# Quantised layer: the second bias by a one-row matmul, and grid passes, last Gelu and results divided anew over the engines

## The chip, the cores and the metric

The kernel runs on one core of a Trainium2 chip. The metric is the device time of one execution in microseconds (us), the median of several runs.

## The reference, cut to what matters

A first layer (a gated feed-forward and a mixture of experts) and an adapter come first. The change touches only the last step, a feed-forward whose inputs are quantised per tensor:

```
def _quant_per_tensor(x):
    scale = jnp.maximum(jnp.max(jnp.abs(x)), MIN_RANGE) / QP      # QP = 127
    return (_ste_round(x / scale), scale)

def _qlinear(x2d, w, b):
    xq, sx = _quant_per_tensor(x2d)
    wq, sw = _quant_per_tensor(w)
    out = jnp.matmul(xq, wq.T) + b[None, :]
    return out * (sw * sx)

h = _qlinear(x.reshape(-1, D), w1, b1)      # 2048 x 256 -> 2048 x 1024
h = jax.nn.gelu(h, approximate=False)
o = _qlinear(h, w2, b2)                     # 2048 x 1024 -> 2048 x 256
x = x + o
```

The scale of the hidden values needs the maximum over all of them, so nothing of the second product can start before the whole first product and its Gelu are done.

## The kernel before, in words

The last block of the kernel (lines 1355 to 1490) does this step. The tokens, 2048 of them, are columns (`TOK`) in the first product and rows, 16 tiles of 128 (`NT`), in the second. The hidden width of 1024 is 8 chunks `f` of 128. Engines wait for each other by semaphores alone, and each engine takes its own list of instructions in order.

Front. VectorE takes the maximum of the input, TensorE turns it (`turn_max`, L950), VectorE takes the top of the row, TensorE spreads it over 128 partitions by a matmul with one row (`spread_max`, L955), and VectorE makes the step and its inverse (L943 to L945). While they do this TensorE keeps busy with matmuls of ones (`keep_warm`, L160): 12 here, 8 and 10 around the second scale. VectorE brings the input to the grid, four chunks of 512 columns (L1415: multiply, add a large constant that rounds); ScalarE subtracts the constant and writes bf16 (L1387). Then VectorE makes the scale `s1` and the scaled first bias (L1416, L1417), which the first Gelu waits for.

First product. For each chunk `f` TensorE does 8 matmuls of 512 columns (L1460) into one half of PSUM, `halves[f % 2]`. ScalarE reads all 2048 columns in one Gelu (L1396); in the first and last chunk it reads two halves of 1024 (L1399). VectorE takes the maximum of each piece (L1422), then the top of all (L1425), and the exchange of `turn_max` and `spread_max` follows for the hidden scale.

Grid passes. VectorE brings each hidden chunk to the grid (L1430). The constant is subtracted by ScalarE for chunks 1, 3, 5, 6 (`act_chunks`, L1404) and by VectorE for 0, 2, 4, 7 (L1435). After chunk 1 VectorE makes `s2` and the scaled second bias `b2s` (L1437, L1438), and GpSimd then adds `b2s` to the residual rows `X`, 8 adds of 128x512 (L1380).

Second product and results. TensorE does chunks 0 to 5 for all 16 tiles, 16 matmuls of 256 columns a chunk (L1477), and chunks 6 and 7 batch by batch, so that the 8 batches come ready one after the other. VectorE makes `bank * s2 + X` for each of them (L1443), and SyncE stores it (L1372). `pR`, the bank of the scale exchange, is the bank of tiles 14 and 15. `b2_sb` holds the second bias on all partitions.

Of the kernel before, what the change touches and what calls it, by code (L numbers as in the profile page):

```python
# [16 lines left out]
P = 128  # L17
F32, F16, BF16, I32 = mybir.dt.float32, mybir.dt.float16, mybir.dt.bfloat16, mybir.dt.int32
ALU = mybir.AluOpType
ACT = mybir.ActivationFunctionType  # L20
# [35 lines left out]
def build(nc, x, xT, itokA, itokC, Wi0, Wi1, Wo, sWi0, sWi1, sWo, g0, g1T, gamma0, beta0, routerT, guT, dnT,  # L56
# [23 lines left out]
    with ExitStack() as ctx:  # L80
# [837 lines left out]
        mvv = mv_all[:, :].rearrange("p (n s) -> p n s", s=2)  # L918
        rstd_all = sb("rstd_all", [P, 2 * NT])
        nmr_all = rstd_all[:, NT:]  # L920
        amax = sb("amax", [P, 2 * NB + 2])
        spread = sb("spread", [P, 64])

        wmax, wtop, wdiag, wall = spread[:, 0:2], spread[0:2, 2:3], spread[0:2, 4:6], spread[:, 6:8]
# [266 lines left out]
        x3q = big[:, o:o + KD * TOK // 2].bitcast(BF16).rearrange("p (k n) -> p k n", k=KD)  # L1191
        x3T = xt_area[:, :].bitcast(F32).rearrange("p (k n) -> p k n", k=KD)
        hq = ffn_area[:, 0:FC * TOK].bitcast(BF16).rearrange("p (f n) -> p f n", f=FC)
        b2s = bet[:, :]

        rows_used, t2_done, t2c_done, m1_done, relu_done, m2_done, pre_done, pre_link = (sem(n) for n in (
            "rows_used", "t2_done", "t2c_done", "m1_done", "relu_done", "m2_done", "pre_done", "pre_link"))
# [6 lines left out]
        with nc.Block() as blk:  # L1204
# [101 lines left out]
            def _(pe):  # L1306
                pe.wait_ge(one_row, 1)
                keep_warm(pe, pM, 12)
                for step in range(-1, NB + 3):
# [33 lines left out]
                    if 0 <= b < NB:  # L1343
# [3 lines left out]
                        for t in range(TB):  # L1347
# [9 lines left out]
        d_link, xt_rdy, xt_dn, xd_rdy, xd_dn = (sem(n) for n in ("d_link", "xt_rdy", "xt_dn", "xd_rdy", "xd_dn"))  # L1357
        s1_done, r1_done, q1_done, mm1_done, g_done = (sem(n) for n in (
            "s1_done", "r1_done", "q1_done", "mm1_done", "g_done"))
        ht_rdy, ht_dn, hd_rdy, hd_dn, b2_done, z_done, rh_done, qh_act, qh_dve, acc_done, o_done, out_stored = (  # L1360
            sem(n) for n in ("ht_rdy", "ht_dn", "hd_rdy", "hd_dn", "b2_done", "z_done", "rh_done",
                             "qh_act", "qh_dve", "acc_done", "o_done", "out_stored"))
        act_chunks = [1, 3, 5, 6]
        acc = [halves[t // 8][:, (t % 8) // 2, (t % 2) * D:(t % 2 + 1) * D] for t in range(NT)]

        with nc.Block() as blk:  # L1366
            @blk.sync
            def _(sp):
                o_rows = out.rearrange("b (t p) d -> p b t d", p=P)
                for b in range(NB):  # L1370
                    sp.wait_ge(o_done, b + 1)
                    sp.dma_start(o_rows[:, b], X3[:, b * TB:(b + 1) * TB, :]).then_inc(out_stored, 16)  # L1372
                sp.wait_ge(out_stored, 16 * NB)

            @blk.gpsimd
            def _(pool):
                pool.wait_ge(b2_done, 1)
                for b in range(NB):
                    xb = X[:, b * TB:(b + 1) * TB, :]
                    nc.gpsimd.tensor_tensor(xb, xb, b2s.unsqueeze(1).to_broadcast([P, TB, D]), ALU.add).then_inc(z_done, 1)  # L1380

            @blk.scalar
            def _(act):
                nc.scalar.activation(tiny[:, 52:53], iota_p[:, :], ACT.Gelu)
                for c in range(NCH):
                    act.wait_ge(r1_done, c + 1)
                    nc.scalar.activation(x3q[:, :, c * CH:(c + 1) * CH], x3T[:, :, c * CH:(c + 1) * CH], ACT.Copy,  # L1387
                                         bias=-MAGIC).then_inc(q1_done, 1)
                act.wait_ge(s1_done, 1)
                for f in range(FC):  # L1390
                    for c in range(2):
                        act.wait_ge(mm1_done, 2 * f + c + 1)
                        if f not in (0, FC - 1):
                            if c == 0:
                                continue
                            nc.scalar.activation(h_all[:, f, :], halves[f % 2][:, :, :].rearrange("p b n -> p (b n)"),  # L1396
                                                 ACT.Gelu, bias=b1s[:, f:f + 1], scale=s1).then_inc(g_done, 2)
                        else:
                            nc.scalar.activation(h_all[:, f, c * TOK // 2:(c + 1) * TOK // 2],  # L1399
                                                 halves[f % 2][:, 2 * c:2 * c + 2, :].rearrange("p b n -> p (b n)"),  # L1400
                                                 ACT.Gelu, bias=b1s[:, f:f + 1], scale=s1).then_inc(g_done, 1)
                for n, f in enumerate(act_chunks):
                    act.wait_ge(rh_done, f + 1)
                    nc.scalar.activation(hq[:, f, :], h_all[:, f, :], ACT.Copy, bias=-MAGIC).then_inc(qh_act, 1)  # L1404

            @blk.vector
            def _(dve):
                v = nc.vector
                lk = linker(dve, d_link)
                v.tensor_reduce(xmax, amax[:, 0:NB], AX, ALU.max).then_inc(xt_rdy, 1)  # L1410
                top_of(dve, lk, pR, 1, xtop[0:1], xdiag[0:1], xt_dn, xd_rdy)
                step_of(dve, lk, pR, 1, xall, xstep, xinv, xd_dn)
                for c in range(NCH):
                    xc = x3T[:, :, c * CH:(c + 1) * CH]
                    v.tensor_scalar(xc, xc, xinv, MAGIC, ALU.mult, ALU.add).then_inc(r1_done, 1)  # L1415
                lk(v.tensor_tensor(s1, xstep, wstep[:, 0:1], ALU.mult))  # L1416
                v.tensor_scalar(b1s, b1_sb, s1, None, ALU.mult).then_inc(s1_done, 1)  # L1417
                parts = [(f, c, TOK // 2) for f in (0, FC - 1) for c in range(2)]
                parts[2:2] = [(f, 0, TOK) for f in range(1, FC - 1)]
                for n, (f, c, size) in enumerate(parts):  # L1420
                    dve.wait_ge(g_done, 2 * f + c + 1 + (size == TOK))
                    last = v.tensor_reduce(amax[:, NB + n:NB + n + 1], h_all[:, f, c * size:(c + 1) * size], AX,  # L1422
                                           ALU.max, apply_absolute_value=True)
                lk(last)
                v.tensor_reduce(hmax, amax[:, NB:NB + len(parts)], AX, ALU.max).then_inc(ht_rdy, 1)  # L1425
                top_of(dve, lk, pR, 1, htop[0:1], hdiag[0:1], ht_dn, hd_rdy)
                step_of(dve, lk, pR, 1, hall, hstep, hinv, hd_dn)

                def to_grid(f):
                    v.tensor_scalar(h_all[:, f, :], h_all[:, f, :], hinv, MAGIC, ALU.mult, ALU.add).then_inc(rh_done, 1)  # L1430
                for f in range(FC):
                    to_grid(f)
                    if f not in act_chunks:
                        dve.wait_ge(rh_done, f + 1)
                        v.tensor_scalar(hq[:, f, :], h_all[:, f, :], MAGIC, None, ALU.subtract).then_inc(qh_dve, 1)  # L1435
                    if f == 1:
                        lk(v.tensor_tensor(s2, hstep, wstep[:, 1:2], ALU.mult))  # L1437
                        v.tensor_scalar(b2s, b2_sb, s2, None, ALU.mult).then_inc(b2_done, 1)  # L1438
                for b in range(NB):
                    dve.wait_ge(acc_done, b + 1)  # L1440
                    dve.wait_ge(z_done, b + 1)
                    bank = halves[b // 4][:, b % 4, :].rearrange("p (t d) -> p t d", t=TB)
                    v.scalar_tensor_tensor(X3[:, b * TB:(b + 1) * TB, :], bank, s2, X[:, b * TB:(b + 1) * TB, :],  # L1443
                                           ALU.mult, ALU.add).then_inc(o_done, 1)

            @blk.tensor
            def _(pe):
                turn_max(pe, xmax, pR, 1, xt_rdy, xt_dn)
                spread_max(pe, xdiag[0:1], pR, 1, xd_rdy, xd_dn)
                keep_warm(pe, pL[1], 12)  # L1450
                for f in range(FC):
                    if f >= 2:
                        pe.wait_ge(g_done, 2 * (f - 1))
                    for c in range(NCH):
                        if f == 0:
                            pe.wait_ge(q1_done, c + 1)
                        if f == 1 and c == 0:
                            pe.wait_ge(d_link, 3)
                        for k in range(KD):
                            last = nc.tensor.matmul(halves[f % 2][:, c, :], w1q[:, k, f * P:(f + 1) * P],  # L1460
                                                    x3q[:, k, c * CH:(c + 1) * CH], start=(k == 0), stop=(k == KD - 1))
                        if c % 2:
                            last.then_inc(mm1_done, 1)
                pe.wait_ge(g_done, 2 * FC)
                keep_warm(pe, pL[1], 8)
                turn_max(pe, hmax, pR, 1, ht_rdy, ht_dn)
                spread_max(pe, hdiag[0:1], pR, 1, hd_rdy, hd_dn)
                keep_warm(pe, pL[1], 10)
                def ready(f):
                    if f in act_chunks:  # L1470
                        pe.wait_ge(qh_act, act_chunks.index(f) + 1)
# [3 lines left out]
                def second(t, f):  # L1475

                    return nc.tensor.matmul(acc[t], hq[:, f, t * P:(t + 1) * P], w2q[f // 4][:, f % 4, :],  # L1477
                                            start=(f == 0 and t % 2 == 0), stop=(f == FC - 1 and t % 2 == 1),
                                            skip_group_check=True)
                for f in range(FC - 2):  # L1480
                    ready(f)
                    for t in range(NT):
                        second(t, f)
                for f in range(FC - 2, FC):
# [42 lines left out]
```

## Time and profile before

| | us |
|---|---|
| runs | 655.92, 656.46, 652.99 |
| median | 655.92 |
| span of the profiled execution | 651.3 |
| TensorE busy | 584.2 |
| VectorE busy | 439.3 |
| ScalarE busy | 279.5 |
| GpSimd busy | 178.3 |

The profile is of one execution; it gives its span, from the first to the last instruction, and no time of its own beside it. Times inside are counted from the start of the span. The block that the change touches begins at about 588.7 us. PE is TensorE, PEld its weight loads, DVE VectorE, ACT ScalarE, POOL GpSimd, SPq the queue of SyncE that issues the stores. PEclk is the granted clock of TensorE: 1.00 is 2.4 GHz and 0.50 is 1.2 GHz; a value between them is a stretch with both. Busy times of neighbours on one engine can overlap by some 0.1 us, since the next instruction begins while the last one ends.

### The profile page before, as it was taken

To read this page: it belongs to the slowest core of one execution; us is meant where nothing else is said; L and a number is where in the kernel's file an instruction comes from. 1 tells how busy PE (TensorE), PEld (TensorE's weight loads), DVE (VectorE), ACT (ScalarE), POOL (GpSimd) and SP (SyncE) were. 2 spreads that over 40 slices of the span, in tenths; PEclk is the share of its full clock that TensorE was granted. 3 is DMA by queue.
4 is the path that set the end of the run, shared out by engine and by line. 5 is a ranking of instruction groups with operands and counts; after the bars stand their busy time and mean duration, and the time that the engine had idled before them with its cause. 6 is when DMAs were issued, how large, how long until landed. Compare 5 with 4: busy or idle time off the path is not lost. (4 is left out here: it accounts for less than half of the span.)

```text
span 651.3 us, 13090 instructions
## 1 busy us (share of the span) xinstructions
PE 584.2 (90%) x4269; PEld 424.5 (65%) x4270; DVE 439.3 (67%) x737; ACT 279.5 (43%) x401; POOL 178.3 (27%) x252
## 2 busy tenths in 40 slices
PE   5888989999999999998877998999999995987674
PEld 3777778878788888877445565666666663553253
DVE  2867796969688796968575453454444663795997
ACT  2665563535455454545010332333333332387622
POOL 1000120302112120302202344555555542640073
PEclk8999999999999999999699999999999999897988
DMA  8655254453625454451201238211111213500003
GB/s 271 235 190 202 74 180 130 162 177 104 208 62 201 133 193 125 148 177 48 64 1 29 62 87 282 92 57 56 56 56 56 64 42 105 178 1 1 0 1 129
DMA packets 51132, 72.31 MB, mean 111 GB/s; under 512 B 9061, under 2 KB 41189, under 8 KB 51110
## 3 DMA queue, kind: packets, MB, share of 16 engines
q1 hardware_dynamic: 47366, 61.79, 29.4%
q0 software_dynamic: 3744, 10.23, 4.9%
q8 instruction: 14, 0.23, 0.1%
q14 instruction: 8, 0.07, 0.0%
HBM read 60.60 MB, written 11.40 MB: 111 GB/s over the span
## 5 line engine op out<-in xcount | busy, mean ns | idle before, releaser
L586 PE MATMUL psum_half<-xt_area,ffn_area 128*128 (+1 forms) x512 | 140.3, 274 | 6.0 <-DVE ffn_area L445 4.3
L588 PE MATMUL psum_half<-xt_area,ffn_area 128*128 (+1 forms) x512 | 140.1, 274 | 0.0
L587 PE MATMUL psum_half<-xt_area,ffn_area 128*128 (+1 forms) x512 | 140.1, 274 | 0.0
L541 DVE SCALAR_TENSOR_TENSOR ffn_area<-stage,ffn_area 128x1024 f16<-128x1024 f32 x48 | 64.7, 1363 | 33.1 <-ACT ffn_area L424 33.1
L607 PE MATMUL psum_half<-ffn_area,hid_hl 128*128 128x256 f16 x256 | 69.9, 273 | 10.6 <-DVE E_out L451 7.3
L411 ACT ACTIVATE gelu_g<-psum_half 128x512 f32<-128x512 f32 x64 | 38.1, 595 | 82.3 <-PE psum_half L588 82.3
L610 PE MATMUL psum_half<-ffn_area,hid_hl 128*128 128x256 f16 x256 | 69.8, 273 | 0.0
L609 PE MATMUL psum_half<-ffn_area,hid_hl 128*128 128x256 f16 x256 | 69.8, 273 | 0.0
L1074 DVE SCALAR_TENSOR_TENSOR hid<-psum_half,xb_sb,gelu_g 128x512 f32<-128x512 f32 x39 | 29.3, 751 | 52.2 <-PE psum_half L1130 52.1
L424 ACT ACTIVATE ffn_area<-stage 128x1024 f16<-128x1024 f32 x48 | 49.5, 1050 | 32.0 <-DMA stage<-in_Wo 28.5
L1128 PE MATMUL psum_half<-moe_area,S_out 128*128 x156 | 59.2, 379 | 1.0 <-DVE S_out L1059 1.0
L586 PEld LDWEIGHTS psum_half<-xt_area,ffn_area 128*128 128x128 f16 x512 | 50.8, 99 | 13.3 <-DVE ffn_area L445 5.1
L519 DVE SCALAR_TENSOR_TENSOR hid<-psum_half,gelu_g 128x512 f32<-128x512 f32 x64 | 44.1, 689 | 22.7 <-ACT gelu_g L411 20.6
L978 POOL DMA_INDIRECT moe_rows<-ffn_area,xb_sb x39 | 39.7, 1017 | 71.8 <-DVE ffn_area L1067 62.7
L160 PE MATMUL psum_half<-ones_h 128*128 128x512 bf16 x162 | 46.4, 450 | 14.3 <-PEq L958 5.6
L1129 PE MATMUL psum_half<-moe_area,S_out 128*128 x156 | 59.1, 379 | 0.0
L1130 PE MATMUL psum_half<-moe_area,S_out 128*128 x156 | 59.1, 379 | 0.0
L588 PEld LDWEIGHTS psum_half<-xt_area,ffn_area 128*128 128x128 f16 x512 | 50.3, 98 | 6.0
L587 PEld LDWEIGHTS psum_half<-xt_area,ffn_area 128*128 128x128 f16 x512 | 50.3, 98 | 5.8
L375 POOL TENSOR_TENSOR tiny<-tiny 1x2 f32<-1x2 f32 x8 | 5.5, 690 | 177.2 <-DVE tiny L464 177.2
L428 ACT ACTIVATE hid_hl<-hid 128x512 f16<-128x512 f32 x64 | 40.0, 626 | 29.5 <-DVE hid L519 20.7
L529 DVE TENSOR_TENSOR hid_hl<-hid,hid_hl 128x512 f16<-128x512 f32 x64 | 48.3, 754 | 1.9 <-ACT hid_hl L428 1.6
(211 smaller groups left out, 1127.8 us busy)
## 6 DMA issues: line engine op xcount, KB each, us to landing
stage<-in_Wi SPq DMA_DIRECT2D x16, 1024.0 KB, 4.9
stage<-in_guT SPq DMA_DIRECT2D x8, 1024.0 KB, 4.9
stage<-in_Wo SPq DMA_DIRECT2D x8, 1024.0 KB, 5.9
stage<-in_dnT SPq DMA_DIRECT2D x8, 512.0 KB, 3.5
ffn_area<-moe_rows SPq DMA_DIRECT2D x16, 256.0 KB, 3.7
moe_area<-in_xT SPq DMA_DIRECT2D x8, 256.0 KB, 4.8
moe_area<-in_sWi SPq DMA_DIRECT2D x4, 512.0 KB, 7.8
xb_sb<-in_x SPq DMA_DIRECT2D x8, 256.0 KB, 2.7
```

The source lines that it names most:

```text
L424: nc.scalar.activation(hi, src, ACT.Copy, scale=scale).then_inc(conv_hi, 1)
L529: nc.vector.tensor_tensor(hid_hl[:, q, 1], hid[:, :, :], hid_hl[:, q, 0], ALU.subtract).then_inc(hl_done, 1)
L541: nc.vector.scalar_tensor_tensor(flat3(lo), src, scale, flat3(hi), ALU.mult, ALU.subtract).then_inc(conv_lo, 1)
L586: nc.tensor.matmul(o, wh[:, k, f], XTh[:, k, tok], start=(k == 0), stop=False)
L587: nc.tensor.matmul(o, wh[:, k, f], XTl[:, k, tok], start=False, stop=False)
L588: last = nc.tensor.matmul(o, wl[:, k, f], XTh[:, k, tok], start=False, stop=(k == KD - 1))
L607: nc.tensor.matmul(pD[:, t, 0:D], hh, woh[:, f, :], start=(p % PAIRS == 0 and c == 0), stop=False)
L609: nc.tensor.matmul(pD[:, t, 0:D], hh, wol[:, f, :], start=False, stop=False)
L610: last = nc.tensor.matmul(pD[:, t, 0:D], hl, woh[:, f, :], start=False, stop=(p % PAIRS == PAIRS - 1 and c == 1))
L1128: nc.tensor.matmul(bank[:, :], xgT[:, 0, k, :], wh, start=(k == 0), stop=False)
L1129: nc.tensor.matmul(bank[:, :], xgT[:, 1, k, :], wh, start=False, stop=False)
L1130: last = nc.tensor.matmul(bank[:, :], xgT[:, 0, k, :], wl, start=False, stop=(k == KD - 1))
```

## The change

The second bias is no longer scaled and added to `X` by VectorE and GpSimd. TensorE adds it unscaled to each accumulator by a float32 matmul of one row (`add_bias`: a row of ones times the row of the bias), which now opens the accumulation; the 16 of them stand where the second and third group of warm-up matmuls stood, and before the second product's first chunk. The first group is 6 matmuls instead of 12. VectorE takes the last two of the four input chunks off the grid. ScalarE takes hidden chunks 1 to 6 off the grid, VectorE 0 and 7. The second half of the last Gelu is two pieces of 512. Of the results, batches 1 and 4 are made by ScalarE (`bank * s2`) and GpSimd (`+ X`), the other six by VectorE, and the stores go in the order 0, 2, 3, 1, 5, 6, 4, 7.

```diff
-        act_chunks = [1, 3, 5, 6]
+        act_chunks = [1, 2, 3, 4, 5, 6]
+        BY_POOL = [1, 4]
+        BY_DVE = [0, 2, 3, 5, 6, 7]
+        STORE_ORDER = [0, 2, 3, 1, 5, 6, 4, 7]
...
             def _(sp):
-                for b in range(NB):
-                    sp.wait_ge(o_done, b + 1)
+                for b in STORE_ORDER:
+                    if b in BY_POOL:
+                        sp.wait_ge(o_pool, BY_POOL.index(b) + 1)
+                    else:
+                        sp.wait_ge(o_done, BY_DVE.index(b) + 1)
                     sp.dma_start(o_rows[:, b], X3[:, b * TB:(b + 1) * TB, :]).then_inc(out_stored, 16)
...
             def _(pool):
-                pool.wait_ge(b2_done, 1)
-                for b in range(NB):
-                    xb = X[:, b * TB:(b + 1) * TB, :]
-                    nc.gpsimd.tensor_tensor(xb, xb, b2s.unsqueeze(1).to_broadcast([P, TB, D]), ALU.add).then_inc(z_done, 1)
+                for b in BY_POOL:
+                    pool.wait_ge(sc_done, BY_POOL.index(b) + 1)
+                    xb = X3[:, b * TB:(b + 1) * TB, :]
+                    nc.gpsimd.tensor_tensor(xb, xb, X[:, b * TB:(b + 1) * TB, :], ALU.add).then_inc(o_pool, 1)
...
             def _(act):
-                for c in range(NCH):
+                for c in range(NCH // 2):
                     act.wait_ge(r1_done, c + 1)
...
+                        elif f == FC - 1 and c == 1:
+                            for d in range(2, 4):
+                                nc.scalar.activation(h_all[:, f, d * CH:(d + 1) * CH], halves[f % 2][:, d, :], ACT.Gelu,
+                                                     bias=b1s[:, f:f + 1], scale=s1).then_inc(g_done, 1)
...
+                act.wait_ge(s2_done, 1)
+                for b in BY_POOL:
+                    act.wait_ge(acc_done, b + 1)
+                    bank = halves[b // 4][:, b % 4, :].rearrange("p (t d) -> p t d", t=TB)
+                    nc.scalar.activation(X3[:, b * TB:(b + 1) * TB, :], bank, ACT.Copy, scale=s2).then_inc(sc_done, 1)
...
             def _(dve):
+                for c in range(NCH // 2, NCH):
+                    dve.wait_ge(r1_done, c + 1)
+                    v.tensor_scalar(x3q[:, :, c * CH:(c + 1) * CH], x3T[:, :, c * CH:(c + 1) * CH], MAGIC, None,
+                                    ALU.subtract).then_inc(q1_dve, 1)
                 lk(v.tensor_tensor(s1, xstep, wstep[:, 0:1], ALU.mult))
                 v.tensor_scalar(b1s, b1_sb, s1, None, ALU.mult).then_inc(s1_done, 1)
-                parts = [(f, c, TOK // 2) for f in (0, FC - 1) for c in range(2)]
-                parts[2:2] = [(f, 0, TOK) for f in range(1, FC - 1)]
+                parts = [(0, 0, 2, 1), (0, 2, 4, 2)] + [(f, 0, 4, 2 * f + 2) for f in range(1, FC - 1)]
+                parts += [(FC - 1, 0, 2, 2 * FC - 1), (FC - 1, 2, 3, 2 * FC), (FC - 1, 3, 4, 2 * FC + 1)]
...
                     if f == 1:
-                        lk(v.tensor_tensor(s2, hstep, wstep[:, 1:2], ALU.mult))
-                        v.tensor_scalar(b2s, b2_sb, s2, None, ALU.mult).then_inc(b2_done, 1)
-                for b in range(NB):
+                        v.tensor_tensor(s2, hstep, wstep[:, 1:2], ALU.mult).then_inc(s2_done, 1)
+                for b in BY_DVE:
                     dve.wait_ge(acc_done, b + 1)
-                    dve.wait_ge(z_done, b + 1)
+                    dve.wait_ge(s2_done, 1)
...
             def _(pe):
-                keep_warm(pe, pL[1], 12)
+                keep_warm(pe, pL[1], 6)
...
-                        if f == 0:
+                        if f == 0 and c < NCH // 2:
                             pe.wait_ge(q1_done, c + 1)
+                        if f == 0 and c >= NCH // 2:
+                            pe.wait_ge(q1_dve, c - NCH // 2 + 1)
...
-                pe.wait_ge(g_done, 2 * FC)
-                keep_warm(pe, pL[1], 8)
+                def add_bias(tiles):
+                    for t in tiles:
+                        nc.tensor.matmul(acc[t], ones[0:1, :], b2_sb[0:1, :], start=(t % 2 == 0), stop=False,
+                                         skip_group_check=True)
+                pe.wait_ge(g_done, 2 * FC + 1)
+                add_bias(range(6))
                 turn_max(pe, hmax, pR, 1, ht_rdy, ht_dn)
+                add_bias(range(6, 8))
                 spread_max(pe, hdiag[0:1], pR, 1, hd_rdy, hd_dn)
-                keep_warm(pe, pL[1], 10)
+                add_bias(range(8, NT - 2))
...
-                                            start=(f == 0 and t % 2 == 0), stop=(f == FC - 1 and t % 2 == 1),
+                                            start=False, stop=(f == FC - 1 and t % 2 == 1),
                                             skip_group_check=True)
                 for f in range(FC - 2):
                     ready(f)
+                    if f == 0:
+                        add_bias(range(NT - 2, NT))
```

## Rows read from the trace of the kernel before

**Rows 1.** The chain of waits from 588 us: start, us, engine, tile, line.
```profile
590.54 4.92 PE psum_half L160 x12
595.46 3.47 PE psum_half L1460 x16
...
599.03 2.07 ACT moe_area L1396
...
601.12 15.51 DVE amax L1422 x8
...
618.75 1.30 DVE moe_area L1430
...
641.95 4.46 PE psum_half L1477 x24
```
**Rows 2.** VectorE's groups by line and shape, 618.7 to 623 us.
```profile
L1430 DVE TENSOR_SCALAR moe_area<-moe_area,spread 128x2048 f32<-128x2048 f32 x3 | 3.8, 1283 | 0.0
L1435 DVE TENSOR_SCALAR ffn_area<-moe_area 128x2048 bf16<-128x2048 f32 x1 | 1.2, 1227 | 0.0
```
**Rows 3.** The grid group again, 623 to 642 us.
```profile
L1430 DVE TENSOR_SCALAR moe_area<-moe_area,spread 128x2048 f32<-128x2048 f32 x6 | 12.5, 2119 | 0.0
```
**Rows 4.** The timeline, VectorE and ScalarE after 622 us: start, duration, instruction.
```profile
622.87 1.28 DVE L1430 TENSOR_SCALAR moe_area<-moe_area,spread 128x2048 f32<-128x2048 f32 x1
624.18 2.17 DVE L1435 TENSOR_SCALAR ffn_area<-moe_area 128x2048 bf16<-128x2048 f32 x1
...
622.53 1.91 ACT L1404 ACTIVATE ffn_area<-moe_area 128x2048 bf16<-128x2048 f32 x1 [9.03 <-DVE moe_area L1430]
628.59 1.91 ACT L1404 ACTIVATE ffn_area<-moe_area 128x2048 bf16<-128x2048 f32 x1 [4.16 <-DVE moe_area L1430]
```
**Rows 5.** GpSimd's adds among the groups by line and shape, 622 to 652 us.
```profile
L1380 POOL TENSOR_TENSOR stage<-stage,bet 128x512 f32<-128x512 f32 x8 | 17.7, 2244 | 38.3 <-DVE bet L1438 38.3
```
**Rows 6.** The timeline of the front, all engines.
```profile
591.16 2.74 DVE L1415 TENSOR_SCALAR xt_area<-xt_area,spread 128x1024 f32<-128x1024 f32 x4
...
591.95 3.90 ACT L1387 ACTIVATE moe_area<-xt_area 128x1024 bf16<-128x1024 f32 x4 [1.72 <-DVE xt_area L1415]
...
594.00 0.23 DVE L1417 TENSOR_SCALAR spread<-tiny,spread 128x8 f32<-128x8 f32 x1
...
596.42 2.30 ACT L1399 ACTIVATE moe_area<-psum_half,spread 128x1024 f32<-128x1024 f32 x2 [0.58 <-PE psum_half L1460]
```
**Rows 7.** Busy time by stretch: PE, PEld, DVE, ACT, POOL (instructions), PEclk, DMA share, GB/s.
```profile
595.00:595.50 0.50, 0.50 (x3) 0.20 (x2) 0.00 (x0) 0.50 (x1) 0.00 (x0) 1.00 0.00 0
...
619.00:622.00 3.00, 3.00 (x10) 1.18 (x9) 2.96 (x3) 0.00 (x0) 0.00 (x0) 0.50 0.00 0
```
**Rows 8.** VectorE's maximum over 512 columns in the timeline.
```profile
585.42 1.27 DVE L1302 TENSOR_REDUCE amax<-xt_area 128x1 f32<-128x512 f32 x2
```
**Rows 9.** TensorE in the timeline: float32, one row, warm-up, second product.
```profile
572.24 1.03 PE L1348 MATMUL psum_half<-ffn_area 65*128 65x256 f32 x4
...
613.62 1.89 PE L160 MATMUL psum_half<-ones_h 128*128 128x512 bf16 x8 [2.31 <-ACT moe_area L1399]
...
617.75 0.38 PE L955 MATMUL psum_half<-spread,ones 1*128 1x1 f32 x2 [0.61 <-DVE spread L938]
...
624.49 3.84 PE L1477 MATMUL psum_half<-E_out,ffn_area 128*128 128x256 bf16 x32 [0.67 <-ACT ffn_area L1404]
```
**Rows 10.** First result, issues and landing of the stores; DMA share and GB/s by stretch.
```profile
642.58 5.92 DVE L1443 SCALAR_TENSOR_TENSOR moe_area<-psum_half,spread,stage 128x512 f32<-128x512 f32 x8 [0.78 <-PE psum_half L1477]
643.36 5.54 SPq L1372 DMA_DIRECT2D out<-moe_area  x8
...
out<-moe_area SPq DMA_DIRECT2D x8, 256.0 KB, 2.3
...
648.00:648.50 0.50, 0.00 (x0) 0.00 (x0) 0.50 (x1) 0.00 (x0) 0.00 (x0) 1.00 1.00 338
...
17.00:18.00 1.00, 1.00 (x11) 0.90 (x10) 0.74 (x2) 1.00 (x2) 0.00 (x0) 1.00 1.02 410
```

More of the change, by code:

```diff
@@ L920, in build @@
         nmr_all = rstd_all[:, NT:]
-        amax = sb("amax", [P, 2 * NB + 2])
+        amax = sb("amax", [P, 2 * NB + 8])
         spread = sb("spread", [P, 64])
@@ L1193, in build @@
         hq = ffn_area[:, 0:FC * TOK].bitcast(BF16).rearrange("p (f n) -> p f n", f=FC)
-        b2s = bet[:, :]
         rows_used, t2_done, t2c_done, m1_done, relu_done, m2_done, pre_done, pre_link = (sem(n) for n in (
@@ L1359, in build @@
             "s1_done", "r1_done", "q1_done", "mm1_done", "g_done"))
-        ht_rdy, ht_dn, hd_rdy, hd_dn, b2_done, z_done, rh_done, qh_act, qh_dve, acc_done, o_done, out_stored = (
-            sem(n) for n in ("ht_rdy", "ht_dn", "hd_rdy", "hd_dn", "b2_done", "z_done", "rh_done",
+        ht_rdy, ht_dn, hd_rdy, hd_dn, rh_done, qh_act, qh_dve, acc_done, o_done, out_stored = (
+            sem(n) for n in ("ht_rdy", "ht_dn", "hd_rdy", "hd_dn", "rh_done",
                              "qh_act", "qh_dve", "acc_done", "o_done", "out_stored"))
-        act_chunks = [1, 3, 5, 6]
+        act_chunks = [1, 2, 3, 4, 5, 6]
+        PIECES_LAST = 4
+        BY_POOL = [1, 4]
+        BY_DVE = [0, 2, 3, 5, 6, 7]
+        STORE_ORDER = [0, 2, 3, 1, 5, 6, 4, 7]
+        sc_done, o_pool, q1_dve, s2_done = sem("sc_done"), sem("o_pool"), sem("q1_dve"), sem("s2_done")
         acc = [halves[t // 8][:, (t % 8) // 2, (t % 2) * D:(t % 2 + 1) * D] for t in range(NT)]
@@ L1415, in _ @@
                     v.tensor_scalar(xc, xc, xinv, MAGIC, ALU.mult, ALU.add).then_inc(r1_done, 1)
+                for c in range(NCH // 2, NCH):
+                    dve.wait_ge(r1_done, c + 1)
+                    v.tensor_scalar(x3q[:, :, c * CH:(c + 1) * CH], x3T[:, :, c * CH:(c + 1) * CH], MAGIC, None,
+                                    ALU.subtract).then_inc(q1_dve, 1)
                 lk(v.tensor_tensor(s1, xstep, wstep[:, 0:1], ALU.mult))
                 v.tensor_scalar(b1s, b1_sb, s1, None, ALU.mult).then_inc(s1_done, 1)
-                parts = [(f, c, TOK // 2) for f in (0, FC - 1) for c in range(2)]
-                parts[2:2] = [(f, 0, TOK) for f in range(1, FC - 1)]
-                for n, (f, c, size) in enumerate(parts):
-                    dve.wait_ge(g_done, 2 * f + c + 1 + (size == TOK))
-                    last = v.tensor_reduce(amax[:, NB + n:NB + n + 1], h_all[:, f, c * size:(c + 1) * size], AX,
+                parts = [(0, 0, 2, 1), (0, 2, 4, 2)] + [(f, 0, 4, 2 * f + 2) for f in range(1, FC - 1)]
+                parts += [(FC - 1, 0, 2, 2 * FC - 1), (FC - 1, 2, 3, 2 * FC), (FC - 1, 3, 4, 2 * FC + 1)]
+                for n, (f, lo, hi, ready) in enumerate(parts):
+                    dve.wait_ge(g_done, ready)
+                    last = v.tensor_reduce(amax[:, NB + n:NB + n + 1], h_all[:, f, lo * CH:hi * CH], AX,
                                            ALU.max, apply_absolute_value=True)
```

## The prediction

> **What bounds the kernel now.** I read the page's busy times first: TensorE is busy for 584.2 of 651.3 us. That share is made in earlier stages; the change lies after 588 us, so I went to the chain of waits from there [rows 1]. From 601.12 VectorE alone carries the chain: eight maximum passes (15.51), then, after a short exchange with TensorE for the scale, its passes over the hidden values until 641.8. Only then do the last 32 matmuls start (641.95), and the stores end the span. So a microsecond taken from VectorE between 601 and 642 is a microsecond of the span, until something else is later.
>
> Next the groups by line and shape, twice: before and after GpSimd starts its bias adds. Before, a pass over 128x2048 takes 1.28 us to the grid and 1.23 off it [rows 2]; after 623 the same passes take 2.1 [rows 3], most of them 2.2, and 2.17 [rows 4]. The timeline excludes ScalarE as the cause: its pass at 622.53 lies beside VectorE's fast 622.87 one, and VectorE is slow from 624.18 while ScalarE idles 4.16 us until 628.59 [rows 4]. What runs throughout is GpSimd, eight adds of 2.24 us [rows 5]. ScalarE's own pass costs 1.91 with and without it [rows 4].
>
> **The change, part by part.** Each instant below is moved from its instant in [rows 1] or in the timeline.
>
> *Front (588 to 601).* Before, the first product waits for the twelve warm-up matmuls (to 595.46), and the first Gelu starts at 596.42 [rows 1, 6]. Now six remain: 4.92/12 = 0.41 each, so they end at 593.0. Chunks 0 and 1 come from ScalarE at 592.95 and 593.95 (3.90/4 each, from 591.95). VectorE rounds four chunks to 593.9 (2.74) and then takes chunks 2 and 3 itself: half of 1.23 [rows 2] each, done at 594.55 and 595.2. The two small scale instructions that follow on VectorE (0.45 together with the waits around them; the second is in [rows 6]) slip from 594.2 to 595.65: they are queued behind the new passes, and the first Gelu waits for them. It starts at 595.7, the second half at 596.9, the Gelu of chunk f = 1 at 598.05 against 599.03, if TensorE has delivered by then. The clock decides that: it was low during the warm-up (0.41 a matmul of 512 columns where the first product takes 0.217, [rows 1]) and full from 595.0 [rows 7], with TensorE at work without a break since 590.5. Chunks arriving every 0.65 to 1 us, with 0.83 us of low-clock matmuls each, keep it about as busy, so I take the same rise; f = 1 is then done at 595.75 + 8 x 0.217 = 597.5. Gain **0.95**. If the clock stays low through f = 1, TensorE is done at about 600.1, and it is a loss of 1.1.
>
> *Maxima.* The six passes of f = 1 to 6 are untouched, and VectorE stays the later engine: 2.2 us a pass against ScalarE's 2.05. Splitting the last Gelu therefore frees nothing (VectorE reaches it 0.6 us after it is there) and costs one pass more: two passes over 512 (0.64 each, [rows 8]) instead of one over 1024 (1.15: the 15.51 in [rows 1] are six of 2.2 and two such): **+0.1**.
>
> *Bias matmuls.* The trace has no one-row matmul of 256 columns. The nearest are the float32 ones of 65 rows: each is issued as two, and four issued together take 1.03 from first start to last end, 0.26 each at most [rows 9]. With the last one's run-out off I estimate 0.217, as the first product's spacing, so 0.43 for a bias tile at the full clock; at the low one twice that. As bounds for one tile I keep 0.3 (two one-row, one-column ones took 0.38 together, [rows 9]) and 0.87. I take 0.43, the same type and columns. Tiles 0 to 5 start when the last Gelu ends (612.85) and take 2.6 + 0.2, to 615.65; the maximum comes at 615.95: hidden. Tiles 6 and 7 take 0.87 behind the transpose, to 617.05, where the spreading matmul behind them could start at 616.9: **+0.15** (0 to 0.9). Tiles 8 to 13 end at 619.9, before the first hidden chunk is there (620.6). Tiles 14 and 15 stand between it and the second product, 0.87; that product starts 0.9 late but has slack, since it waits for ScalarE's chunks. The inverse scale is ready at 618.73 - 0.95 + 0.1 + 0.15 = 618.05.
>
> *Grid passes.* The way from the inverse scale to the end of the second grid pass is unchanged, 622.49 - 618.75 = 3.74, at 621.8. ScalarE now takes chunks 1 to 6: 6 x (1.91 + 0.02) = 11.6, to 633.4. VectorE's grid passes, 1.28 each without GpSimd, are all done by 630 and its own last chunk by 631.3: hidden. TensorE needs 16 x 0.12 = 1.92 a chunk (sixteen of 256 columns at the full clock, [rows 9]) against ScalarE's 1.93, so it keeps up, one chunk behind. What is late next is **ScalarE**. The last 32 matmuls start at 633.55 instead of 641.95: **-8.4**.
>
> *Tail.* VectorE takes six of the eight results, 0.74 each (5.92/8, [rows 10]); ScalarE and GpSimd make two, 0.6 (half of a 1024-column pass out of PSUM, [rows 6]) and at most 2.24 [rows 5]. The first result pass starts 0.63 after the matmuls (641.95 to 642.58 before), and ends at 634.92; with the second at 635.14 to 635.9 and four more behind it the last ends at 638.85; before they ended from 643.33 to 648.5. But the stores follow: from 644.5 to 650 the DMA engines are full at about 340 GB/s [rows 10], so 2.1 MB take 6.2 us whichever engine makes the results. First issue to end of span was 651.3 - 643.36 = 7.94; I keep that, and add 0.2 as the second result comes later than its store could start. GpSimd's later result is wanted at 639.7 and is there by 639.0 even at 2.24. End of span 634.96 + 7.94 + 0.2 = 643.1, that is **-8.2**. A store landed 2.3 us after its issue (median of the eight, [rows 10]), which leaves no sign of a queue, so they may be paced by the results; then the end is 638.85 + 2.4 (2.3 and the issue) = 641.3 (the other bound).
>
> The Trainium skill's page "SBUF — State Buffer", section "The DMA setup-cost knee", puts the limit of the DMA side at 436 GB/s; an estimate by it is 4.8 us for the stores. Stores here show 338, and the loads at the start reach 410 [rows 10], so the trace leaves room toward that figure, and the second bound is a rival below.
>
> **Sum.** The span of the profiled execution is 651.3; its own total isn't on the page, and I take the 4.6 us to the median 655.92 as what lies around it, unchanged. 655.92 - 8.2 = **647.7**. Single runs spread over 652.99 to 656.46, which widens any range by some 1.7 either way.
>
> **The rivals.**
> *Stores paced by results.* End at 641.3: **645.9**. For it: that landing time. Against: the DMA share stands at 1.0 while they run.
> *Front stays at the low clock.* The 0.95 becomes -1.1: **649.8**. For it: the rise came only after 4.5 us of unbroken work, and TensorE now waits for single chunks.
> *GpSimd is not the cause of the slow passes.* Then four grid passes at 2.2, and the last pair of 2.2 + 2.17, end at 636.3 instead of 633.4: **650.6**. The timeline [rows 4] speaks against it.
> *The one-row matmuls don't hold the clock.* The clock was low from 619 to 622, in the middle of 128-row warm-up matmuls, after TensorE had done little since the burst that ended at 615.5 [rows 7, 9]. If it falls the same way with the bias tiles in the warm-up's place, say at 614: tiles 0 to 5 end at 617.1, 6 and 7 at 619.1, the inverse scale comes at 620.25, tiles 8 to 13 end at 624.9, 14 and 15 at 626.6. The first chunk at the low clock (16 x 0.205 = 3.3, half of 0.41 a matmul) ends at 629.9, and with the clock then back TensorE, not ScalarE, is last: 629.9 + 5 x 1.92 = 639.5. **653.7**, no change that can be told.
> *The same, and the clock does not come back.* Place: the second product; eight chunks at 3.3 end at 653.2, then 0.75 for the last result and 2.4 for its store: 656.4 against 651.3, **661.0**, slower. It turns slower once two chunks beyond the first stay low (1.4 each) and passes 0.5% with the fourth. Against it: the low stretches of this block ended after 3 and 4.5 us of 128-row work [rows 1, 7].
>
> **Chances.** Forecast 0.62, stores paced by results 0.08, front low 0.12, GpSimd innocent 0.03, clock lost for a while 0.10, lost for good 0.05. A measurement of this kernel tells about 0.5% from no change, 652.6 to 659.2. The first four lie below that: faster 0.85; clock lost for a while is the same, 0.10; lost for good is slower, 0.05. The range from 645.2 to 652.8 takes in the first four with the spread of the runs and leaves out the clock cases and some of the edge.
>
> **What would show it.** Right: VectorE's passes all at 1.23 to 1.28 between 618 and 632; ScalarE without gaps from about 621.8 to 633.4 and on the chain in VectorE's place; a granted clock of 1.0 from 595 on; the first Gelu of f = 1 near 598; about 8 us from first store to the end. Wrong: a granted clock of 0.5 in the bias tiles or behind them, TensorE gapless in the second product, a spreading matmul more than 0.9 us late, or passes still at 2.2 without GpSimd.

## The result, and the profile after

The changed kernel takes 649.9 us (median of 8 runs, 644.71 to 652.86) against 654.12 before (8 runs): a ratio of 0.9929, interval 0.9902 to 0.9955. Faster, inside the range, but by 0.7% where 1.25% was forecast. The profiled execution has a span of 651.1 us, nearly that of before, and belongs to the slowest of the runs (652.86); so 1.8 us lie around a span, not the 4.6 that the prediction took from the median. The profile of before came from a run faster than its median.

The stages ahead of the block end at a different time in each execution, by several microseconds and whatever the change. So from here on instants are counted from the block's first instruction, the table load on ScalarE (588.73 in the trace of before, 589.82 after). Each instant is the start or end of one row of the timeline minus that start. The block is the time to the inverse scale and the two stretches behind it, added up; the first full Gelu lies within the first of them.

| kernel | first full Gelu (f = 1) starts | inverse scale ready | from there to the first result | from there to the end of the span | block |
|---|---|---|---|---|---|
| before | 10.30 | 29.98 | 23.87 | 8.72 | 62.57 |
| after | 9.08 | 32.53 | 19.90 | 8.85 | 61.28 |
| bias of 128 rows | 8.94 | 28.87 | 15.44 | 8.77 | 53.08 |
| gap filled | 8.94 | 30.22 | 19.14 | 8.87 | 58.23 |
| no bias | 8.94 | 28.68 | 15.44 | 8.87 | 52.99 |
| before, no GpSimd adds | 10.45 | 30.13 | 16.00 | 8.72 | 54.85 |
| 128 rows, 12 warm-ups | 10.19 | 30.12 | 15.44 | 8.82 | 54.38 |
| 128 rows, results on VectorE | 8.93 | 28.87 | 15.43 | 8.67 | 52.97 |
| 128 rows, chunks as before | 8.94 | 28.87 | 15.61 | 8.81 | 53.29 |
| 128 rows, last tiles early | 9.01 | 28.94 | 15.44 | 8.81 | 53.19 |

The chain of waits of the changed kernel, from 613 us (start, us, engine, tile, line):

```profile
613.75 5.48 PE psum_half L1487 x12
619.23 0.30 PE psum_half L950
619.54 2.00 PE psum_half L1487 x4
621.54 0.22 PE psum_half L955 x2
621.76 7.04 PE psum_half L1487 x16
628.79 14.30 PE psum_half L1503 x108
```

Where VectorE stood on the chain [rows 1], TensorE now stands: all 32 instructions of the 16 bias tiles (L1487) are on it, and behind them the second product without a gap. ScalarE, which the forecast had behind the scale, isn't there. The maximum is ready on VectorE at 616.76, but TensorE takes its instructions in order and turns it only behind the first twelve bias instructions, 2.4 us later:

```profile
616.59 0.17 DVE L1445 TENSOR_REDUCE spread<-amax 128x1 f32<-128x11 f32 x1
...
619.16 0.37 PE L950 MATMUL psum_half<-ident,spread 128*1 128x128 f32 x1
```

The stretches (PE, PEld, DVE, ACT, POOL busy and instructions, PEclk, DMA share, GB/s) say why the bias instructions are slow:

```profile
612.00:614.00 2.00, 0.25 (x1) 0.25 (x2) 2.00 (x2) 1.70 (x3) 0.00 (x0) 0.80 0.00 0
614.00:616.00 2.00, 2.00 (x5) 1.56 (x6) 2.00 (x4) 0.00 (x0) 0.00 (x0) 0.50 0.00 0
...
626.00:628.00 2.00, 2.00 (x6) 1.59 (x5) 2.00 (x4) 1.84 (x2) 0.00 (x0) 0.50 0.00 0
630.00:632.00 2.00, 2.00 (x11) 1.44 (x10) 2.00 (x2) 2.00 (x2) 0.00 (x0) 0.50 0.00 0
632.00:634.00 2.00, 2.00 (x13) 1.47 (x12) 1.97 (x3) 2.00 (x2) 0.00 (x0) 0.58 0.00 0
634.00:636.00 2.00, 2.00 (x21) 1.79 (x19) 0.63 (x1) 2.00 (x2) 0.00 (x0) 1.00 0.04 8
```

The granted clock falls to 0.50 at 613.2, 2 us into the pause in which TensorE waits for the last Gelu and half a microsecond before the first bias instruction (0.80 is the mean of that stretch). So the one-row matmuls can't have begun this fall. It stays there for 20.5 us, though TensorE is busy for all but the first half of one; it is back at 633.7, 5 us after the second product has begun. Twelve bias instructions, then four, then sixteen pass without bringing it back. Against the low stretch of 3.4 us before (618.9 to 622.3, most of it in [rows 7]), this is the whole scale exchange and the first chunk and a half of the second product. In the groups by line and shape, 612 to 652 us, the passes themselves are as forecast:

```profile
L1487 PE MATMUL psum_half<-gam,ones 1*128 1x256 f32 x32 | 14.7, 642 | 2.6 <-ACT moe_area L1407 2.6
...
L1415 ACT ACTIVATE ffn_area<-moe_area 128x2048 bf16<-128x2048 f32 x6 | 10.9, 1896 | 12.5 <-DVE moe_area L1450 12.5
...
L1450 DVE TENSOR_SCALAR moe_area<-moe_area,spread 128x2048 f32<-128x2048 f32 x8 | 9.8, 1283 | 0.0
...
L1387 POOL TENSOR_TENSOR moe_area<-moe_area,stage 128x512 f32<-128x512 f32 x2 | 2.5, 1268 | 57.7 <-ACT moe_area L1420 57.7
```

VectorE's eight grid passes take 1283 ns each, all of them, where six took 2119 [rows 3]. A bias instruction is issued every 0.46 us (5.48/12). The stores, by issue, landing and stretch:

```profile
643.03 5.12 SPq L1379 DMA_DIRECT2D out<-moe_area  x8
...
out<-moe_area SPq DMA_DIRECT2D x8, 256.0 KB, 2.8
...
648.00:650.00 2.00, 0.00 (x0) 0.00 (x0) 0.00 (x0) 0.00 (x0) 0.00 (x0) 0.50 1.02 343
```

All eight are issued within 5.12 us instead of 5.54 [rows 10], and each lands 2.8 us after its issue instead of 2.3; the end lies 8.1 us behind the first issue, 7.9 before.

### The profile page after: what moved, and what is told of

Its sections match the earlier page's. It is cut to its first block and busy times, and to the rows that moved or that the text cites. A ratio compares the mean times of both kernels' runs of the same rounds, so it can differ in the third digit from the quotient of the medians.

```text
span 651.1 us, 13074 instructions
## 1 busy us (share of the span) xinstructions
PE 593.2 (91%) x4277; PEld 433.6 (67%) x4278; DVE 427.2 (66%) x735; ACT 283.0 (43%) x404; POOL 163.9 (25%) x246
## 5 line engine op out<-in xcount | busy, mean ns | idle before, releaser
L160 PE MATMUL psum_half<-ones_h 128*128 128x512 bf16 x138 | 39.5, 450 | 12.0 <-PEq L958 5.6
```

## The experiments

Theory: the one-row matmuls let the clock fall, or keep it low once it has fallen. Rivals: the pause ahead of them does; any float32 matmul does; or the rest of the change is worth only the 4 us that were measured.

**Bias of 128 rows.** Identity times the bias, which lies on all partitions, puts the bias into each row of the accumulator as the row of ones did: the same instructions but for the rows.

```diff
-nc.tensor.matmul(acc[t], ones[0:1, :], b2_sb[0:1, :], start=(t % 2 == 0), stop=False,
+nc.tensor.matmul(acc[t], ident[:, :], b2_sb, start=(t % 2 == 0), stop=False,
```

> The changed kernel with each bias matmul made of 128 rows instead of one (identity times the bias, which lies on all partitions): same 32 float32 instructions, same 256 columns, same places. Theory A (matmuls of one row let the clock fall, the cause being their one row): the granted clock stays at 1.0 from about 597 to the end, the first twelve instructions take about 2.8 us instead of 5.5, ScalarE and not TensorE is on the chain in the second product, 645 to 646.5 us. Theory B (the 2.6 us in which TensorE is idle before them let it fall, rows do not matter): clock 0.5 in the bias matmuls as in the changed kernel, 649 to 650.5 us. Theory C (float32 instructions of whatever rows): as B.

Measured: 642.13 us (6 runs), ratio 0.9809, interval 0.9776 to 0.9842. Its stretches and, under them, its bias instructions, ScalarE's passes and the last weight loads (PEld) of the second product in the timeline; the last line is from its chain of waits:

```profile
610.00:612.00 2.00, 1.25 (x6) 1.12 (x7) 2.00 (x2) 0.70 (x2) 0.00 (x0) 1.00 0.00 0
612.00:614.00 2.00, 1.94 (x11) 1.39 (x10) 1.60 (x5) 0.00 (x0) 0.00 (x0) 1.00 0.00 0
616.00:618.00 2.00, 1.90 (x9) 1.33 (x7) 1.97 (x2) 0.00 (x0) 0.00 (x0) 1.00 0.00 0
618.00:620.00 2.00, 1.67 (x11) 1.41 (x12) 2.00 (x4) 0.49 (x1) 0.00 (x0) 1.00 0.00 0
...
610.75 2.86 PE L1487 MATMUL psum_half<-gam,ident 128*128 128x256 f32 x12 [2.71 <-ACT moe_area L1407]
...
619.51 10.91 ACT L1415 ACTIVATE ffn_area<-moe_area 128x2048 bf16<-128x2048 f32 x6 [8.80 <-DVE moe_area L1450]
...
630.47 3.39 PEld L1503 LDWEIGHTS psum_half<-XN,ffn_area 128*128 128x128 bf16 x32 [0.16 <-ACT ffn_area L1415]
...
621.47 10.50 PE psum_half L1503 x92
```

The clock holds through the same pause (2.71 us) and the same float32 columns; twelve instructions take 2.86 instead of 5.48. The float32 type is out as a cause. The pause by itself doesn't explain the loss: the four kernels with 128 rows further below have it too (2.5 to 2.7 us), and their granted clock is 1.00 from 600 to 634. Why the clock fell in the pause of the changed kernel's traced execution and not in these five isn't shown. This is the lowest median of the study, and its interval lies clear of the changed kernel's; it is 3 us below the least that was expected. In its trace the stages ahead of the block, which the change doesn't touch, also end early (586.82 against 588.73 before).

Also expected was ScalarE on the chain in the second product. The chain has TensorE there (last line), since TensorE shows no gap; but its weight loads start a chunk every 1.80 us, from 621.47 to 630.47, and each time they were waiting for ScalarE.

**The gap filled.** The bias keeps its one row; eight 128-row warm-up matmuls stand in the pause ahead of it.

```diff
+pe.wait_ge(g_done, 2 * (FC - 1))
+keep_warm(pe, pL[1], 8)
 pe.wait_ge(g_done, 2 * FC + 1)
 add_bias(range(6))
```

> The changed kernel with 8 warm-up matmuls of 128 rows more, put into the 2.6 us in which TensorE waits for the last Gelu; the bias matmuls keep their one row. Theory A: the clock falls all the same, some us later, within the bias matmuls; 648 to 650 us. Theory B: the clock holds through the bias matmuls, 645 to 646.5 us.

Measured: 650.93 us (9 runs), 0.9928 (0.9898 to 0.9958), no better than the changed kernel. Timeline and stretches:

```profile
612.84 1.89 PE L160 MATMUL psum_half<-ones_h 128*128 128x512 bf16 x8 [0.35 <-ACT moe_area L1403]
615.20 3.19 PE L1487 MATMUL psum_half<-gam,ones 1*128 1x256 f32 x12 [0.48 <-ACT moe_area L1407]
618.63 2.07 PE L1487 MATMUL psum_half<-gam,ones 1*128 1x256 f32 x4
...
614.00:616.00 2.00, 1.52 (x8) 0.89 (x7) 2.00 (x2) 1.15 (x2) 0.00 (x0) 1.00 0.00 0
616.00:618.00 2.00, 2.00 (x10) 1.46 (x8) 1.97 (x4) 0.00 (x0) 0.00 (x0) 0.90 0.00 0
618.00:620.00 2.00, 2.00 (x5) 1.24 (x5) 0.54 (x3) 0.00 (x0) 0.00 (x0) 0.50 0.00 0
```

The clock now falls later, within the one-row matmuls, with pauses of only 0.35 and 0.48 us ahead of them. The first twelve get most of the full clock (3.19) and the inverse scale comes 2.3 us earlier than in the changed kernel, but the second product again starts at the low clock: 5.2 us of the block are lost against 128 rows, 8.2 in the changed kernel. So in this trace the clock fell without the long pause, at 617.6, 2.4 us into one-row work, and in both traces the one-row work that followed didn't bring it back: it rose only in the second product, at 631.2 here. The time, 0.9 us above what was expected, is no better without the pause than with it.

All runs together agree: the mean granted clock of a run is 0.955 to 0.973 in the 17 runs of these two kernels with one row (median 0.965), and 0.969 to 0.979 in the 22 runs of the five kernels with 128 rows (median 0.974).

**No bias.** The second bias is left out of the output, and the warm-up groups of 8 and 10 stand in its places.

```diff
-add_bias(range(6))
+keep_warm(pe, pL[1], 8)
...
-add_bias(range(6, 8))
...
-add_bias(range(8, NT - 2))
+keep_warm(pe, pL[1], 10)
...
-if f == 0:
-    add_bias(range(NT - 2, NT))
```

> The changed kernel with the second bias left out of the output and the 8 and 10 warm-up matmuls of the kernel before in the places of the bias matmuls. If the rest of the change brings what the prediction worked out (7.9 us from the grid passes, about 1 from the front, nothing from the tail): 645 to 646 us, the last 32 matmuls about 8.5 us earlier than before. Rival (the rest of the change brings only the 4 us that were measured, and the bias matmuls cost nothing): 649 to 650.

Measured: 644.81 us (6 runs), 0.9861 (0.9823 to 0.9899). Its block is 0.1 us shorter than with bias tiles of 128 rows: at the full clock the sixteen tiles cost nearly nothing, and the rest of the change is worth 9.6 us of the block. The rival falls. The trace has the full clock from 596 to 638, behind a pause of 2.78 us; two of the six runs, without a trace, have mean clocks of only 0.964 and 0.966, so 128-row groups with pauses between them may not hold it every time.

**Before, without the GpSimd adds.** The kernel before with the eight adds left out; its output lacks the second bias.

```diff
-for b in range(NB):
-    xb = X[:, b * TB:(b + 1) * TB, :]
-    nc.gpsimd.tensor_tensor(xb, xb, b2s.unsqueeze(1).to_broadcast([P, TB, D]), ALU.add).then_inc(z_done, 1)
...
-dve.wait_ge(z_done, b + 1)
```

> The kernel before with the eight GpSimd adds left out (the output lacks the second bias), nothing else changed: ScalarE and VectorE share the grid passes as before. If GpSimd alone slows VectorE's passes: all eight at 1.28 and four at 1.23, the last 32 matmuls 7.8 us earlier, 646 to 647 us, so that dividing the passes anew between ScalarE and VectorE is worth less than 1 us. Rival (ScalarE's passes or something else slows them): passes still at 2.2, 653 to 654.5.

Measured: 645.34 us (6 runs), 0.9890 (0.9847 to 0.9934). VectorE's groups, 618 to 634 us:

```profile
L1427 DVE TENSOR_SCALAR moe_area<-moe_area,spread 128x2048 f32<-128x2048 f32 x8 | 10.0, 1281 | 0.0
L1432 DVE TENSOR_SCALAR ffn_area<-moe_area 128x2048 bf16<-128x2048 f32 x4 | 4.9, 1227 | 0.1
```

With GpSimd silent every pass is fast, and the way to the first result is 7.9 us shorter with the old division of the passes. The median is 0.7 us below what was expected, that of the kernel without bias 0.2.

**Parts of the change, one undone at a time, on the kernel with 128 rows.** These four ran together on another chip than the first four, so they are compared by their blocks and with each other. The split of the last Gelu has no run of its own.

```diff
-keep_warm(pe, pL[1], 6)
+keep_warm(pe, pL[1], 12)
```

> The kernel with bias matmuls of 128 rows, and 12 warm-up matmuls in front of the first product again instead of 6. If the front gained because the first product no longer waits for the warm-up: counted from the first instruction of the changed block, the first full Gelu starts about 1 us later than with 6 (10.2 instead of 8.9 us), as before the change, and the time is 0.5 to 1.4 us longer, 642.6 to 643.5. Rival (the six matmuls fewer gain nothing, since the first Gelu waits for VectorE's scales either way): the same start within 0.2 us, 642.

Measured: 646.09 us (4 runs), 0.9873 (0.9834 to 0.9912). The first Gelu of this kernel in the timeline:

```profile
597.80 2.30 ACT L1410 ACTIVATE moe_area<-psum_half,spread 128x1024 f32<-128x1024 f32 x2 [2.36 <-PE psum_half L1481]
```

It waits for TensorE. With six warm-ups (the kernel with 128 rows) it waits for VectorE's scale:

```profile
593.57 2.30 ACT L1410 ACTIVATE moe_area<-psum_half,spread 128x1024 f32<-128x1024 f32 x2 [1.52 <-DVE spread L1437]
```

The first full Gelu starts 1.25 us later and the block is 1.3 longer, so the shorter warm-up is worth 1.3. Taking two input chunks off the grid on VectorE gains only 0.1 unless the warm-up ends sooner, too: with 12 it starts at 10.19, before the change at 10.30.

```diff
-BY_POOL, BY_DVE = [1, 4], [0, 2, 3, 5, 6, 7]
-STORE_ORDER = [0, 2, 3, 1, 5, 6, 4, 7]
+BY_POOL, BY_DVE = [], [0, 1, 2, 3, 4, 5, 6, 7]
+STORE_ORDER = [0, 1, 2, 3, 4, 5, 6, 7]
```

> The kernel with bias matmuls of 128 rows, and all eight results made by VectorE and stored in order, as before the change. If the stores set the end (DMA share 1.0 at 340 GB/s): first store to end of span stays 8.0 us within 0.2, and the time is the same, 642 to 642.5. Rival (the results pace the stores): the last result comes 0.9 us later and the end with it, 643.

Measured: 644.88 us (4 runs), 0.9838 (0.9794 to 0.9883); the time expected was missed by 2.4 us, as by 1.3 to 2.8 in the other three of this group. Their blocks begin at 589.61 to 590.61, where that of the kernel with 128 rows began at 586.82. Issue of its stores, and a stretch:

```profile
635.61 5.00 SPq L1379 DMA_DIRECT2D out<-moe_area  x8
...
637.00:639.00 2.00, 0.85 (x8) 0.51 (x6) 2.00 (x4) 0.00 (x0) 0.00 (x0) 1.00 1.03 342
```

Its last result comes 1.1 us later after the first (5.36 instead of 4.26), and the end doesn't move: 7.9 us behind the first issue, 8.0 with the split. The split of the results gains nothing; the stores set the end.

```diff
-act_chunks = [1, 2, 3, 4, 5, 6]
+act_chunks = [1, 3, 5, 6]
```

> The kernel with bias matmuls of 128 rows, and the hidden chunks divided as before the change (ScalarE 1, 3, 5, 6; VectorE 0, 2, 4, 7). If it was GpSimd's adds and not the division that held the passes up: VectorE needs 8 x 1.28 + 4 x 1.23 = 15.2 us from the inverse scale to the last chunk, against 14.7 with six chunks on ScalarE, so the last 32 matmuls come at most 0.7 us later and the time is 642 to 643. Rival (the new division carries the gain): 4 us and more, 646 or above.

Measured: 644.25 us (4 runs), 0.9840 (0.9804 to 0.9877). In its timeline ScalarE waits for VectorE's grid passes, and the last weight loads wait for ScalarE:

```profile
629.67 3.71 ACT L1415 ACTIVATE ffn_area<-moe_area 128x2048 bf16<-128x2048 f32 x2 [1.74 <-DVE moe_area L1450]
...
632.06 1.23 DVE L1455 TENSOR_SCALAR ffn_area<-moe_area 128x2048 bf16<-128x2048 f32 x1
633.43 3.39 PEld L1503 LDWEIGHTS psum_half<-XN,ffn_area 128*128 128x128 bf16 x32 [0.16 <-ACT ffn_area L1415]
```

VectorE's last pass ends at 633.29 and ScalarE's at 633.38, so the two are done together. The first result comes 0.2 us later. Giving ScalarE six chunks is worth no more than that.

```diff
 add_bias(range(8, NT - 2))
+pe.wait_ge(d_link, 8)
+add_bias(range(NT - 2, NT))
...
-if f == 0:
-    add_bias(range(NT - 2, NT))
```

> The kernel with bias matmuls of 128 rows, with the last two bias tiles put right behind the others, once VectorE has read the spread maximum, so that nothing stands between the first hidden chunk and the second product. TensorE is without a gap from the second hidden chunk on in the kernel with 128 rows, so its start decides: it comes 0.5 us earlier, and the last 32 matmuls 0.3 to 0.5 us earlier, 641.6 to 642. Rival (ScalarE's last chunk decides): no change of the last 32 matmuls.

Measured: 644.82 us (4 runs), 0.9843 (0.9803 to 0.9883). The second product's first chunks:

```profile
622.46 1.91 PE L1505 MATMUL psum_half<-E_out,ffn_area 128*128 128x256 bf16 x16
...
625.33 5.52 PE L1505 MATMUL psum_half<-E_out,ffn_area 128*128 128x256 bf16 x48 [0.96 <-ACT ffn_area L1415]
```

TensorE starts 0.6 us earlier and then waits 0.96 for ScalarE, where it waited 0.26 with the tiles in between; the first result doesn't move (15.44). The expectation was wrong: it read the later chunks, which run without a gap, as a sign that TensorE paces them, though each starts as ScalarE delivers it (the weight loads under the kernel with 128 rows).

## Why the prediction was right or wrong

*What bounds the kernel, and GpSimd as the cause of the slow passes:* right. Rows 3 and 4 were enough to name it, and the runs without the adds put 7.9 us on it; with the new division (128 rows) the stretch from the inverse scale to the first result is 23.87 - 15.44 = 8.4 shorter, where the forecast's instants give 7.7. The page "SBUF — State Buffer" of the Trainium skill, "Who interferes with whom", has an exclusive lock between GpSimd and a VectorE pass that uses both ports. An estimate by it, with both strictly in turn, is 1.28 + 1.27 = 2.55 a pair (the 1.27 from GpSimd's adds in the tail); the trace shows 2.24 [rows 5], so the lock's direction agrees, and for the size the measured 2.24 stands. By the same section of the Trainium skill GpSimd's two adds in the tail should be undisturbed, as VectorE's result passes read only one SBUF tensor. The trace agrees: 1268 ns each beside those passes, against 2244 beside the grid passes.

*Front, 0.95:* right in kind, small. The table has 1.22 after and 1.36 with 128 rows. The pieces it was made of were a little short: two chunks on VectorE end 1.21 after the rounding passes, not 1.3, and the two half Gelus take 2.19 to the start of the next with 128 rows, not 2.35. The low-clock rival of the front didn't occur: the clock is full from 596.1 in the changed kernel, 6.3 us into the block as before.

*Maxima, +0.1:* right; 15.56 against 15.51 [rows 1].

*Bias matmuls, +0.15:* the step that failed. Its sizes were good: 2.86 for twelve instructions at the full clock against 2.8, and 0.46 each at the low one against 0.43. What failed is the clock that the sum took for granted, "0.43 for a bias tile at the full clock". From the first full Gelu to the inverse scale it takes 0.25 longer than before with 128 rows (28.87 - 8.94 against 29.98 - 10.30), just the 0.1 and 0.15 forecast, and 3.8 longer with one row (32.53 - 9.08). The signs that the prediction named for being wrong are there: a clock of 0.50 in the bias tiles and behind them, a second product without a gap, and a spreading matmul 31.5 us into the block where the forecast has 28.3. The case stood among the rivals, "the one-row matmuls don't hold the clock", with 0.10 and 653.7; it is what the profile shows, in kind and nearly in size: an inverse scale 1.5 us late assumed, 2.55 seen, and a block of 60.3 against 61.28. The fall came sooner than it assumed, 0.55 us before the first bias instruction instead of 1.15 behind it. By the clocks of the runs it deserved most of the chance. Rows 9 had 65-row and one-column matmuls, and the sum borrowed the clock of the first for an instruction that shares with them all but the rows; nothing in the trace of before shows a stretch of one-row work at either clock.

*Grid passes:* ScalarE's six passes take 10.91, not 11.6 (1.82 each in a row, less than the 1.91 of one alone that the sum used), and that is the 0.7 by which the stretch came out better. ScalarE does come last, as forecast, but only where the clock holds.

*Tail, nothing gained:* right. Results made in 4.26 us instead of 5.36 left the end where it was. The stores run at 343 GB/s with one waiting for the other (2.8 us to land against 2.3), so the rival of stores paced by results falls. The Trainium skill's page "SBUF — State Buffer", "The DMA setup-cost knee", has 436 GB/s as the limit of the DMA side. These stores don't reach it, nor the 4.8 us estimated by it: 343 was measured.

*The sum:* with the clock held, the block is 9.5 shorter, not 8.2 (front 0.4 better, passes 0.7, and the tail's allowance of 0.2 not needed). In the profiled execution the low clock gives 8.2 of it back and 1.3 remain; the median run keeps about 4. Why runs of one kernel differ so isn't settled. Their spans go with the mean granted clock (643.0 us at 0.973, 651.1 at 0.955), which fits a clock that falls at a different time in each, but only one of the eight has a trace. Five have 0.963 to 0.967, as the traced run of the kernel with the gap filled (0.965), whose block lost 5.2; an estimate by that run is 9.5 - 5.2 = 4.3 for such a run, about what the median keeps. The run at 0.973 stands among those with 128 rows and may have kept the clock. So that 649.9 lies within the range is luck: a gain larger than forecast, less a loss at the bias tiles that the sum had at 0.15.

## What to carry to other kernels

Work that fills TensorE's pauses must be checked for the clock, not only for its columns: with useful one-row matmuls in place of the warm-up ones TensorE stayed busy, and the block lost 8.2 us in the traced execution. Where a broadcast operand lies on all partitions anyway, identity times the operand takes the same number of instructions as a row of ones and has 128 rows; five traces of it show the full clock throughout. Between one row and 128, and with other types than float32, nothing was run. And before dividing passes anew between engines, take away the neighbour that slows them: silencing GpSimd was worth 7.9 us, the new division behind that 0.2, the split of the results nothing.

## What the runs showed of the hardware that was not expected

With the pause filled, TensorE's granted clock went from 2.4 to 1.2 GHz while the engine was busy, 2.4 us into float32 matmuls of one row; 1.89 us of 128-row matmuls had ended 0.48 us ahead of them. In the changed kernel the clock fell in the pause of 2.58 us ahead of the one-row matmuls and stayed at 1.2 GHz through 14.7 us of them. The same matmuls with 128 rows ran at 2.4 GHz in five traces, behind pauses of 2.5 to 2.7 us.
